# A Mamba mixer block with experts: VectorE does the taps of B and C ahead of the decayed B and the masked product of C and B

**Profiler page.** The page is one execution under the profiler, slowest core; times in us unless marked ns, Lnnn a source line. Parts: engine busy times, 40 slices in busy tenths (PEclk is TensorE's granted clock), DMA queues, the critical chain, the costliest instruction groups (busy, mean ns, idle before and its releaser), DMA issues. The chain is left out here.

```text
span 1171.0 us, 20871 instructions
## 1 busy us (share of the span) xinstructions
PE 1024.1 (87%) x7476; PEld 916.4 (78%) x7476; DVE 887.5 (76%) x2218; ACT 656.0 (56%) x1605; POOL 360.7 (31%) x274
## 2 busy tenths in 40 slices
PE   5689999999999999999999999999999755787830
PEld 5678989899999989899989989898998545565620
DVE  6787979797979796979797878888786758585530
ACT  5747475656565656665665657565746225464520
POOL 1131313131313131322313131314132210688854
PEclk9889999999999999999999999999999775797775
DMA  8010101010111111110102010202010221799874
GB/s 268 12 36 20 55 20 55 19 55 29 46 36 37 37 37 37 37 46 28 55 20 73 2 72 2 73 1 72 1 55 1 91 50 36 206 201 184 170 93 62
DMA packets 47268, 71.24 MB, mean 61 GB/s; under 512 B 12144, under 2 KB 19056, under 8 KB 47152
## 3 DMA queue, kind: packets, MB, share of 16 engines
q1 hardware_dynamic: 37856, 48.42, 12.8%
q0 software_dynamic: 9312, 21.52, 10.0%
HBM read 42.47 MB, written 28.51 MB: 61 GB/s over the span
## 5 line engine op out<-in xcount | busy, mean ns | idle before, releaser
L401 PE MATMUL bank<-uL,WH 128*128 128x256 f32 x1088 | 323.0, 297 | 20.8 <-ACT XC L726 15.8
L401 PE MATMUL bank<-uH,WL 128*128 128x256 f32 x1088 | 309.2, 284 | 0.0
L401 PE MATMUL bank<-uH,WH 128*128 128x256 f32 x1088 | 308.7, 284 | 0.0
L401 PEld LDWEIGHTS bank<-uL,WH 128*128 128x128 f32 x1088 | 207.9, 191 | 38.7 <-ACT XC L726 18.0
L401 PEld LDWEIGHTS bank<-uH,WL 128*128 128x128 f32 x1088 | 208.2, 191 | 1.3
L401 PEld LDWEIGHTS bank<-uH,WH 128*128 128x128 f32 x1088 | 207.8, 191 | 0.0
L1050 DVE SCALAR_TENSOR_TENSOR XC<-RAW,CW,XC 128x256 f32<-128x256 f32 x384 | 186.9, 553 | 0.0
L718 ACT COPY RAW<-bank 128x256 f32<-128x256 f32 x144 | 54.0, 375 | 167.2 <-DVE XC L1050 70.1
L373 POOL TENSOR_TENSOR XC<-XC 128x512 f32<-128x512 f32 x48 | 62.0, 1292 | 219.0 <-ACT XC L780 216.7
L357 POOL TENSOR_TENSOR M<-M,CBM 128x512 f32<-128x512 f32 x64 | 86.0, 1363 | 68.7 <-ACT M L752 68.7
L593 PE MATMUL bank<-OL,GH 128*128 128x512 f32 x256 | 104.2, 407 | 0.0
(11 more groups left out here) (233 smaller groups left out, 2266.2 us busy)
## 6 DMA issues: line engine op xcount, KB each, us to landing
U<-u SPq DMA_DIRECT2D x16, 512.0 KB, 3.7
X<-u SPq DMA_DIRECT2D x16, 512.0 KB, 3.7
out<-X SPq DMA_DIRECT2D x16, 512.0 KB, 2.8
normed<-XN SPq DMA_DIRECT2D x16, 512.0 KB, 2.8
W<-w SPq DMA_DIRECT2D x12, 256.0 KB, 3.9
W<-w SPq DMA_DIRECT2D x24, 128.0 KB, 4.7
XC<-w_in SPq DMA_DIRECT2D x2, 512.0 KB, 6.3
XD<-w_in SPq DMA_DIRECT2D x2, 512.0 KB, 8.0
```

The costliest lines, as they stand in the source:

```text
L401: mm = nc.tensor.matmul(out, w[:, c, wcols], x[:, c, ucols], start=k == 0, stop=k == 3 * DC - 1)
```

**Old kernel.**

| what | value |
|---|---|
| median of 3 runs | 1170.1 us (1168.83 to 1170.61) |
| the profiled execution, its own time | 1173.14 us |
| its span in the trace | 1171.0 us |
| TensorE matmul (PE) busy | 1024.1 us, 87% |
| TensorE weight load (PEld) busy | 916.4 us, 78% |
| VectorE (DVE) busy | 887.5 us, 76% |
| ScalarE (ACT) busy | 656.0 us, 56% |
| GpSimd (POOL) busy | 360.7 us, 31% |
| in 398 to 456 us (about one step): PE, DVE, ACT, POOL busy | 56.90, 48.43, 35.73, 15.58 of 58.00 us |
| granted TensorE clock in that stretch | 1.00 |

**Reference program.**

```python
zxbcdt = u @ W_in.T
z, xBC, dt = ...                      # 1024, 1024 + 64 + 64, 8 columns
dt = softplus(dt + dt_bias)
xBC = silu(causal_conv(xBC, W_conv, 4 taps) + b_conv)
x, B, C = ...                         # 8 heads x 128, 64, 64
A_dt = -exp(A_log) * dt
# in chunks: within a chunk, and carried from chunk to chunk
Y_diag = einsum('bclhn,bcshn,bhcls,bcshp->bclhp', C, B, exp(segsum(A_dt)), x * dt)
states = einsum('bclhn,bhcl,bclhp->bchpn', B, exp(A_cumsum[-1] - A_cumsum), x * dt)
Y_off  = einsum('bclhn,bchpn,bhcl->bclhp', C, carried_states, exp(A_cumsum))
y = (Y_diag + Y_off) + x * D
g = y * silu(z)
out = (g * rsqrt(mean(g * g) + EPS) * norm_w) @ W_out.T
```

**Modification.** In VectorE's step function the call that does the taps of tile 0 moves ahead of the two calls that write BD and CBM. No instruction is added or removed, and the other engines' programs stay as they are.

```diff
@@ -1220,10 +1220,12 @@
                     c_decay(m, c)
                 if end and front:
                     norm2(n - 2)
+
+
+                convs(0)
                 if back:
                     b_decay(m, c)
                     cb_mask(m)
-                convs(0)
                 convs(1, 2)
                 if back and front:
                     carry(m, c, 0)
```

**Effect.** Run time went down by 1.5%.

The changed kernel took 1151.6 us (median of 4 runs, 1150.8 to 1155.4) beside 1170.3 us (1168.8 to 1170.6) for the kernel before: a ratio of 0.985, 95% interval 0.983 to 0.987, 18.6 us faster. The direction held; the gain was more than twice the 8 us expected.

The account below looks back on a forecast made before the run. The prediction took TensorE to bound the kernel, so only its gaps count: 0.9 us gained less 0.4 us lost is 0.5 us a step, about 8 us over 15 steps, giving 1162 us, range 1155 to 1172 us.

Parts of the forecast that it names:

- GpSimd draws out the taps of B and C: VectorE behind BD and CBM: taps meet GpSimd's work from 411.50 us, 1.38 us at the median against 0.48 free.
- they would run freely in their new place: VectorE: copies and three taps start at 410.07 us, need about 1.8 us; last tap starts near 411.4, just ahead of GpSimd.
- BD and CBM, reading PSUM, would not be drawn out under GpSimd: VectorE after the taps: neither drawn out; BD done at 413.2 us instead of 411.4, CBM ready near 413.7.
- TensorE would wait 0.3 to 0.5 us at the states for a later BD: TensorE at the states matmuls: waits 0.3 to 0.5 us because BD is done at 413.2 us instead of 411.4.
- closing the gap before tile 6: TensorE waiting for ScalarE's evacuation L726, itself held by the taps of B and C: up to 0.9 us a step gained.
- the net is 0.9 - 0.4 us: TensorE per step: gap gain less wait for BD, 0.5 us, over 15 steps about 8 us.
- the next pair of taps: VectorE after the taps of B and C: takes over part of the stretching, but ends about 1 us earlier than before.
- The way to the slow side: Last tap misses GpSimd's start, held 1.90 us; TensorE waits 2.5 us at states: 24 us, 1194 us; slower chance 0.20.

**Why the prediction was right and wrong.**

The main cause of the 18.6 us, and of 13.4 of the 17.7 us between the two traces: VectorE's taps work on SBUF alone and are held while GpSimd multiplies, and the new order lets them run ahead of GpSimd or after less of it, while BD and CBM, which read PSUM, run beside it unhindered. So the taps of tiles 1 to 4 end 1.2 us earlier in each step, ScalarE's SiLU of the first gate tile ends at 28.80 instead of 30.00 us into the step, and TensorE's gap before the third gate tile closes (a projection tile of z, which waits for that SiLU). That is worth 0.65 us a step. The gap before projection tile 6, which waits for ScalarE's evacuation of tile 4, closes too, worth 0.64 us, and a wait for the later BD costs 0.33 us. With most of GpSimd's multiplications left out, the old order took 1143.7 us and the new one 1147.4 us: with little of GpSimd's work to avoid, the change only costs.

Step by step:

- That GpSimd draws out the taps of B and C, and that they would run freely in their new place: right, though the margin was thin. The three took 1.52 us (before, 5.02 us in the step compared), and none of 48 took over 486 ns.
- That BD and CBM, reading PSUM, would not be drawn out under GpSimd: right, 1.28 and 0.48 us as before. The Trainium skill has the rule behind both, in "SBUF — State Buffer", section "Who interferes with whom": a VectorE instruction with two inputs from SBUF contends with a GpSimd instruction that reads SBUF, one with at most one such input outside the two-port modes does not, and the loser waits for the whole instruction. The traces agree: a tap, with RAW and BC both from SBUF, took 1.38 us at the median against 0.48 free, and a GpSimd mask multiplication takes 1.3 us at the median; BD, with one input from PSUM, kept its time. The copies between RAW and TAIL have only one input and were held all the same (1.82 us after, 0.17 us free); in which mode they ran no trace shows.
- That TensorE would wait 0.3 to 0.5 us at the states for a later BD: right, 0.33 us.
- That closing the gap before tile 6 gives up to 0.9 us: mis-sized. It measured 0.54 us plus 0.10 us after it. I read it in a step that is 0.34 us longer than the others (56.50 beside 56.16 us), where the gap was 0.32 us wider, and took the sum of waits of the weight-load queue (5.7 us over 340 to 660 us) for time lost; the matmuls themselves show 2.9 us there.
- The step that failed: that this gap is what the kernel pays for, so that the net is 0.9 - 0.4 us. The gap before tile 6 was not binding. When tile 0 got a RAW place of its own and that gap closed alone, the third gate tile still began at 30.05 us, the step stayed at 56.14 us, and the kernel took 1166.7 us, 0.2% less than the kernel before beside it (1170.4 us, runs from 1166.6 to 1173.2). What had been gained was given back, 0.44 us of 0.64 at tiles 7 and 8, which wait by way of ScalarE for the taps of tiles 1 and 2, and the rest before the third gate tile. What binds is the end of these later taps. The term that the sum lacked is the second gap, 0.54 + 0.11 us. The prediction saw that the next pair of taps ends about 1 us earlier and gave it no price, though that pair, by way of tiles 3 and 4, is what the second gap waited for; it ended 1.2 us earlier. The true sum is 0.64 + 0.65 - 0.33 = 0.96 us a step, 14.4 us over 15 steps; the traces show 13.4 us in the 14 full steps that they mark.
- The way to the slow side (the last tap held by GpSimd, BD at 415.2 us) did not come about. Moving only CBM behind the taps, with BD left in front, showed what a late start costs: there the later taps of B and C were held, 4.55 us for three, the regular step won nothing (56.17 us), and the kernel took 1165.8 us.

Of the rest, about 4.3 us in the two profiled executions, the traces show where it lies but no run isolates its cause. The first step mark came 0.6 us earlier after (119.11 for 119.75 us), but so it did in the kernel with a place of its own for tile 0 (119.06 us), whose regular steps gained nothing. Two steps of before took 57.0 us, with a mean granted clock of 0.93 in their stretch from 8 to 32 us, where all other full steps of both kernels have 1.00 (2.4 GHz); and the last step of the mixer took 42.12 us at a mean granted clock of 0.84, against 40.12 us at 0.91 after. The kernel with a place of its own for tile 0, whose regular steps are as long as before's, had no such steps and a last one of 39.73 us at 0.91; the one with only CBM behind the taps had none either. So 2 to 4 us of a difference here can go with the clock without the steady step having changed; whether the smaller gaps make the falls rarer stays open.

**What to carry to other kernels.**

Follow a released wait down the step until the next place where the same engine waits: a gap that closes is worth only what is not given back there, and closing the first of two gaps fed by one chain gave nothing here in a regular step. Where GpSimd and VectorE work at the same time, try to order VectorE's queue so that what reads PSUM falls under GpSimd's instructions and what works on SBUF alone falls outside them, and look at what the move does to the engines behind: CBM alone behind the taps made GpSimd 0.82 us late and won nothing in a step. Measure a gap on a pipelined engine from start to start, in a step of the usual length.

**What the runs showed of the hardware.**

A VectorE instruction of three columns was held about as long as a large one: a copy of 128x3 took 1.75 us before, against 0.16 us free, and a tap of 128x256 1.38 us at the median, against 0.48. In the step of 514.00 us of before one copy and three taps, 524.35 to 531.03 us, fell beside GpSimd's four multiplications, 524.16 to 530.75 us: about one VectorE instruction got through for each of GpSimd's. GpSimd was hardly held in return (1.90 and 1.95 us for the same multiplication before and after), but it took 2.10 us when a tap started 0.13 us ahead of it.

The granted clock fell within full steps as well: in the step of 288.21 us of before its mean was 0.59 and 0.56 over 306 to 310 us, near the lower of its two levels (1.2 of 2.4 GHz), just behind the gap before tile 6; TensorE was idle for 0.17 us over 304 to 306 us, ahead of the fall, and for 0.22 us over 306 to 308 us, in which it begins. Twelve other full steps of the same execution had that gap and a granted clock of 1.00. These are stretches of the kernel before: their length, then busy time of PE, PEld, DVE, ACT and POOL with their counts, granted clock, share of the DMA engines and GB/s.

```profile
304.00:306.00 2.00, 1.83 (x12) 1.31 (x11) 1.97 (x5) 0.67 (x2) 0.96 (x1) 1.00 0.84 228
306.00:308.00 2.00, 1.78 (x9) 1.78 (x10) 2.00 (x6) 0.58 (x3) 0.00 (x0) 0.59 0.09 34
308.00:310.00 2.00, 2.00 (x17) 1.77 (x18) 1.97 (x7) 2.00 (x6) 1.01 (x1) 0.56 0.00 0
```
